# One strided VectorE sum and one transposition in place of eight matmuls, in the expert stage of layer 1

## The chip, the cores and the metric

The program runs on one core of a Trainium2 chip. Its time is the device time of one execution, in microseconds (us). Three executions of the kernel before took 739.33, 740.2 and 741.13 us; the median, 740.2 us, is the time before.

## The reference, cut to what matters

The model is four layers, each an attention part and a feed-forward part, on an input of 16 batches of 128 rows by 128 columns. The change is in the feed-forward part of layer 1 only, a dense mixture of experts:

```python
logits = einsum('bsd,ed->bse', x1, router_w) + router_b          # 8 experts
rw = softmax over the 2 best, spread over the 8 columns           # other columns 0
ye = silu(einsum('bsd,eod->bseo', x1, expert_w) + expert_b)       # all 8 experts are computed
combined = einsum('bse,bseo->bso', rw, ye)                        # the weighted sum
moe_out = einsum('bsd,od->bso', combined, out_w) + out_b
h = rmsnorm(x1 + moe_out, norm_w)
return h + gelu(h @ ff_down_w.T + ff_down_b) @ ff_up_w.T + ff_up_b
```

What the change touches is `combined` and the form in which `out_w` is then applied to it: the next matmul needs `combined` with its features on the partitions, so the sum over the experts has to be transposed.

## The kernel before

The kernel is written engine by engine: for each part of each layer there is a function with the instructions of TensorE, one for VectorE, one for ScalarE and one for GpSimd, in the order in which that engine executes them. No scheduler reorders anything. The engines meet at semaphores: `wait_ge` holds an engine until a semaphore has reached a count, `then_inc` raises one when an instruction is done. An engine that waits holds back everything behind it in its own order.

All 16 batches of the activations lie in SBUF throughout. They are worked through in four groups of four batches (`NG` = 4, `GB` = 4). Layer 1's feed-forward part is a software pipeline over the groups: turn i of the main loop computes the eight expert tiles of group i, finishes group i-1 and i-2, and prepares group i+1 and i+2. In each turn, for each batch b of the group:

- TensorE computes two expert tiles (`expert(i, m)`, lines 1294 and 1296, m = 2b and 2b+1): 128 rows by 512 columns, four experts side by side, in one of three PSUM banks. A bias matmul in bf16 starts the tile and a float32 matmul ends it.
- ScalarE applies SiLU to the tile (line 1044) into one of four buffers `e_ye`.
- VectorE multiplies each of the four experts' columns by that row's weight (`weighted(i, m)`, line 1189, the "weighting" below) into one of four buffers `e_ys`.
- TensorE adds up and transposes in one go (`combined(i, b)`, line 1311): eight float32 matmuls, one per expert, with the identity as the moving operand, accumulated in a quarter of PSUM bank 2.

After the four batches of a group, ScalarE copies the bank to `e_combT` (line 1050), TensorE applies `out_w` (line 1317), and VectorE adds the bias and `x1` and squares (lines 1195 and 1198). The mean square is a matmul (line 1323), its inverse root is on ScalarE (lines 1054 and 1057), the scaling on VectorE (line 1202, `scaled`). Then come the small feed-forward matmuls (lines 1327, 1331 and 1338), the GELU on ScalarE (line 1074), and two updates of the activations on VectorE (lines 1173 and 321).

Beside this the same engines prepare the next groups: the normalised input of group i+2 (VectorE lines 257 to 248 for its statistics, GpSimd line 295 for the root, VectorE line 1151 for `r_shift`, ScalarE line 1066 to apply it), its transposition (TensorE line 309), the convolution's taps (ScalarE line 1032, VectorE lines 1140 and 1141) and its pointwise matmul (TensorE line 1281), SiLU (ScalarE line 1037), `x1` (VectorE line 1157), the router's logits (TensorE line 1286, VectorE lines 1161 to 1164) and the ranking of the experts (VectorE lines 358 to 368 and 1178 to 1181).

VectorE's weightings wait for ScalarE, and from the fifth on also for `l1f_combT_psum`, the count of batches that TensorE has added up, since a buffer of `e_ys` may be written again only then. TensorE's `combined` waits for `l1f_ys`, the count of weightings.

Of the kernel before, what the change touches and what calls it, by code (L numbers as in the profile page):

```python
# [22 lines left out]
ALU = mybir.AluOpType  # L23
# [4 lines left out]
AX_X = mybir.AxisListType.X  # L28

B, S, D = 16, 128, 128  # L30
GB = 4
# [97 lines left out]
def build(nc, x_in, ctx_in, ctxT_in, cell_in, seq_in, imask_in, pack_in, out, layers=LAYERS):  # L129
    with ExitStack() as stack:  # L130
# [69 lines left out]
        def by4(k):  # L200
            return bank[k][:, :].rearrange("p (b s) -> p b s", b=GB)
# [761 lines left out]
        def l1a_pe(pe):  # L963
# [19 lines left out]
            for k in range(NG * GB + 2):  # L983
# [17 lines left out]
        e_max, e_sum, e_rsum = work(GB), work(GB), work(GB)  # L1001
        e_gelu = work(GB, S, p=HID1 + 1)
        e_ye = work(4, 4 * D)
        e_ys = work(4, 4 * D)
        e_combT = work(GB, S)
        assert areas[0] <= AHEAD2
        e_left, e_mid = sb("e_left", [1, E1 * D]), sb("e_mid", [1, E1 * D], BF16)
        e_bias = sb("e_bias", [96, E1 * D], BF16)
        l1f_tap, l1f_conv, l1f_pw_psum, l1f_silu, l1f_x1, l1f_logit_psum, l1f_shift, l1f_exp, \
            l1f_ye_psum, l1f_ye, l1f_ys, l1f_combT_psum, l1f_combT, l1f_out_psum, l1f_sq, \  # L1010
            l1f_ms_psum, l1f_rr, l1f_h, l1f_down_psum, l1f_gelu, l1f_hT_psum, l1f_part = (
                sem(f"l1f_{n}") for n in "tap conv pw_psum silu x1 logit_psum shift exp ye_psum ye ys "
                "combT_psum combT out_psum sq ms_psum rr h down_psum gelu hT_psum part".split())
        NE = 2 * GB

        def l1f_norm_of(i):
# [137 lines left out]
        def l1f_dve(dve, ended):  # L1154
# [28 lines left out]
            def weighted(i, m):  # L1183
                n = i * NE + m
                b, half = divmod(m, 2)
                dve.wait_ge(l1f_ye, n + 1)
                if n >= 4:
                    dve.wait_ge(l1f_combT_psum, n // 2 - 1)
                dve.tensor_tensor(e_ys[:, n % 4, :].rearrange("p (e d) -> p e d", e=4),  # L1189
                                  e_ye[:, n % 4, :].rearrange("p (e d) -> p e d", e=4),  # L1190
                                  bc(e_rw[:, b, 4 * half:4 * half + 4], 4, -D), ALU.mult).then_inc(l1f_ys, 1)

            def mixed(i):
                dve.wait_ge(l1f_out_psum, i + 1)
# [13 lines left out]
            for i in range(NG + 1):  # L1208
                more = i + 1 < NG
                normed_next = i + 2 <= NG and l1f_normed(i + 2)  # L1210
                if i >= 2:
                    first_part(i - 2)
                if i == NG and L2A < layers:
                    l2a_a_dve(dve, 0)
                if i < NG:
                    weighted(i, 0)
                    weighted(i, 1)
                if more:
                    l1f_taps_dve(dve, ended, i + 1)
                if i < NG:  # L1220
                    weighted(i, 2)
                if i >= 2:
                    update_dve(dve, L1F, i - 2, 6)
                if i == NG and L2A < layers:
                    l2a_max_dve(dve, ended, 0)
                if i < NG:
                    weighted(i, 3)
                if i:
                    mixed(i - 1)
                if more:  # L1230
                    x1(i + 1)
                if normed_next:
                    norm_stats_dve(dve, ended, *l1f_norm_of(i + 2))
                if i + 1 == NG and L2A < layers:
                    l2a_const_dve(dve)
                if i == NG and L2A < layers:
                    norm_apply_dve(dve, L2A, 1)
                    l2a_end_dve(dve, ended, 0)
                    l2a_scaled_dve(dve, 0, 0)
                if i < NG:  # L1240
                    weighted(i, 4)
                    weighted(i, 5)
                if normed_next:
                    l1f_nshift_dve(dve, i + 2)
                if more:
                    logits(i + 1)
                if i < NG:
                    weighted(i, 6)
                    weighted(i, 7)
                    if i + 1 == NG and L2A < layers:  # L1250
                        l2a_gates_dve(dve, 0)

                def tail():
                    if i:
                        scaled(i - 1)

                if more:
                    ranks(tail)
                    shares(i + 1)
                else:  # L1260
                    tail()
                if i == 0:
                    for k, w in enumerate(("l3_W1T", "l3_W2T")):
                        last = dve.tensor_reduce(g_sum[:, k, 0:1], W(w), AX_X, ALU.add, apply_absolute_value=True)
                    last.then_inc(l3f_sum, 1)
                if i == NG - 1:
                    if L2A < layers:
                        l2a_forget_dve(dve, 0)
                        norm_stats_dve(dve, ended, L2A, 1)
# [8 lines left out]
        def l1f_pe(pe):  # L1278
# [24 lines left out]
            def combined(i, b):  # L1303
                p = i * GB + b
                if b == 0 and i:
                    pe.wait_ge(l1f_combT, i)
                for e in range(E1):
                    n, at = 2 * p + e // 4, e % 4 * D
                    if at == 0:
                        pe.wait_ge(l1f_ys, n + 1)  # L1310
                    mm = pe.matmul(by4(2)[:, b, :], e_ys[:, n % 4, at:at + D], W("ident"), start=(e == 0), stop=(e == E1 - 1))  # L1311
                mm.then_inc(l1f_combT_psum, 1)

            def mixed(i):
                pe.wait_ge(l1f_combT, i + 1)
# [1397 lines left out]
```

## Time and profile before

| | |
|---|---|
| median of three executions | 740.2 us |
| the profiled execution | 745.74 us, of which 744.0 us are its span |
| mean granted TensorE clock over the span | 0.876 of full speed |
| TensorE matmul (PE) busy | 612.7 us, 82% of the span |
| VectorE (DVE) busy | 510.9 us, 69% |
| ScalarE (ACT) busy | 365.5 us, 49% |
| GpSimd (POOL) busy | 164.1 us, 22% |

The span is what lies between the first and the last instruction; 1.74 us of the profiled execution lie around it. Busy shares are of the whole program, which has eight parts with different limits; the stage of the change is the stretch from about 230 to 327 us. "Idle before" a group of instructions is the time in which its engine stood still just ahead of it, with the instruction that ended the wait. The granted clock of 1.00 is TensorE's 2.4 GHz and 0.50 is 1.2 GHz.

### The profile page before, as it was taken

The page shows a single profiled execution, that of the slowest core. Times are in us where ns is not written, and L with a number is a line of the kernel's source. Part 1 is how long each engine was busy: PE and PEld are TensorE (multiplying, and loading weights), DVE is VectorE, ACT ScalarE, POOL GpSimd, SP SyncE. Part 2 cuts the span into 40 slices and gives each one's busy share as a digit, 9 for nine tenths or more (in the row PEclk, how much of TensorE's full clock was granted, in tenths as well). Part 3 has the DMA queues.
Part 4 walks back from the last instruction along what each step waited for, and adds up shares of the span by engine and source line. Part 5 has one row for each costly group of instructions (what it writes and reads, how often), then busy time and mean ns, then how long its engine had stood idle before and what let it go on. Part 6 is the DMA issues. An engine that isn't in the chain of part 4 may idle for free.

```text
span 744.0 us, 11670 instructions
## 1 busy us (share of the span) xinstructions
PE 612.7 (82%) x4326; PEld 416.4 (56%) x4326; DVE 510.9 (69%) x1163; ACT 365.5 (49%) x855; POOL 164.1 (22%) x171
## 2 busy tenths in 40 slices
PE   4654940499997998989987879999889999999786
PEld 2543410196674665657876445656575666665465
DVE  5787798879986766655656866766645686686253
ACT  4421578380015564555233255655556777767111
POOL 3116100079851016000000022223250011000010
PEclk9865885689998999986555899999999999999799
DMA  9500000000000000000000000000000000000000
GB/s 318 255 0 0 1 0 0 0 1 1 1 1 0 1 0 1 1 1 1 0 1 1 0 0 1 2 1 1 1 1 1 2 2 1 3 2 2 1 28 30
DMA packets 3511, 12.42 MB, mean 17 GB/s; under 512 B 512, under 2 KB 640, under 8 KB 3328
## 3 DMA queue, kind: packets, MB, share of 16 engines
q1 hardware_dynamic: 3456, 11.69, 4.1%
q8 instruction: 34, 0.56, 0.3%
q14 instruction: 21, 0.17, 0.1%
HBM read 10.64 MB, written 1.05 MB: 16 GB/s over the span
## 4 chain that ended last, share of the span: by engine, by line
PE 43%; issue 27%; DVE 23%; ACT 5%; POOL 2%; DVEq 0%; POOLq 0%
PE bank L2000 3%; PE bank L782 3%; PE bank L2357 2%; PE bank L2092 2%; PE bank L2048 2%; PE bank L979 2%; PE bank L2063 2%; PE bank L2081 2%; PE bank L2366 2%; PE bank L801 2%; PE bank L1311 2%; PE bank L1296 2%; PE bank L2002 2%; DVE area L934 1%; PE bank L309 1%
## 5 line engine op out<-in xcount | busy, mean ns | idle before, releaser
L295 POOL TENSOR_TENSOR rstd<-var,minus_half 128x4 f32<-128x4 f32 x28 | 29.5, 1053 | 311.3 <-DVE var L248 311.3
L2243 ACT ACTIVATE area<-bank,area 128x128 f32<-128x128 f32 x256 | 73.1, 398 | 19.3 <-DVE area L2278 19.3
L1986 POOL TENSOR_TENSOR area<-area 128x512 f32<-128x512 f32 x32 | 32.6, 1042 | 81.8 <-DVE area L1909 81.8
L2278 DVE TENSOR_REDUCE area<-bank 128x4 f32<-128x512 f32 x64 | 41.1, 685 | 12.1 <-PE bank L2357 12.0
L1828 ACT ACTIVATE area<-bank,area 128x128 f32<-128x128 f32 x128 | 36.3, 377 | 25.2 <-DVE area L1918 25.2
L882 POOL TENSOR_TENSOR area<-ctx,k_rot 128x512 f32<-128x512 f32 x32 | 40.9, 1315 | 0.0
L2000 PE MATMUL bank<-xnT,pack 128*128 128x512 f32 x64 | 36.4, 669 | 5.1 <-DVE area L1884 2.6
L795 PE MATMUL bank<-onesb,identb 128*128 128x512 bf16 x30 | 8.8, 466 | 34.3 <-ACT area L642 34.3
L979 PEld LDWEIGHTS bank<-area,pack 128*128 128x128 f32 x256 | 30.5, 192 | 11.1 <-DVE area L934 7.7
L2366 PE MATMUL bank<-pack,area 128*128 128x128 f32 x256 | 35.2, 278 | 1.5 <-ACT area L2243 1.1
L2357 PE MATMUL bank<-area 32*128 32x512 f32 x128 | 36.1, 640 | 0.0
L1296 PE MATMUL bank<-pack,area 128*128 128x512 f32 x64 | 34.6, 622 | 0.0
L2366 PEld LDWEIGHTS bank<-pack,area 128*128 128x128 f32 x256 | 28.0, 141 | 11.6 <-issue 6.9
L2284 DVE COPY area<-bank 128x512 f32<-128x512 f32 x32 | 22.0, 689 | 17.9 <-PE bank L2366 14.9
L1311 PEld LDWEIGHTS bank<-pack,area 128*128 128x128 f32 x256 | 30.8, 192 | 6.3 <-issue 6.3
L979 PE MATMUL bank<-area,pack 128*128 128x128 f32 x256 | 31.6, 277 | 3.0 <-DVE area L934 3.0
L1189 DVE TENSOR_TENSOR area<-area 128x512 f32<-128x512 f32 x32 | 22.0, 702 | 16.8 <-ACT area L1044 13.4
L1799 ACT ACTIVATE area<-bank 128x512 f32<-128x512 f32 x28 | 16.2, 600 | 32.3 <-PE bank L2000 23.5
L1884 DVE COPY area<-bank 128x512 f32<-128x512 f32 x20 | 13.7, 690 | 26.4 <-PE bank L2000 18.4
L1044 ACT ACTIVATE area<-bank 128x512 f32<-128x512 f32 x32 | 18.5, 596 | 26.8 <-PE bank L1296 26.7
L1311 PE MATMUL bank<-pack,area 128*128 128x128 f32 x256 | 31.1, 275 | 0.0
L972 PE MATMUL bank<-area,pack 128*128 128x512 f32 x64 | 29.9, 595 | 0.9 <-DVE area L934 0.9
(348 smaller groups left out, 1515.9 us busy)
## 6 DMA issues: line engine op xcount, KB each, us to landing
pack<-in_pack SPq DMA_DIRECT2D x1, 4309.5 KB, 19.8
out<-x_all SPq DMA_DIRECT2D x4, 256.0 KB, 2.2
pack<-in_pack SPq DMA_DIRECT2D x1, 576.0 KB, 10.0
x_all<-in_x SPq DMA_DIRECT2D x2, 256.0 KB, 4.0
area<-in_cell SPq DMA_DIRECT2D x2, 256.0 KB, 4.7
area<-in_seq SPq DMA_DIRECT2D x2, 256.0 KB, 5.4
ctxT<-in_ctxT SPq DMA_DIRECT2D x2, 256.0 KB, 5.4
ctx<-in_ctx SPq DMA_DIRECT2D x2, 256.0 KB, 5.8
```

The costliest lines, as they stand in the source:

```text
L882: pool.tensor_tensor(r_kv[:, n, :].rearrange("p (d h e) -> p d h e", d=DH8, h=8), l1a_half(v, n, False), l1a_half(k, n, True), ALU.mult).t ...
L972: pe.matmul(bank[l1a_bank(t)][:, :], W("causalT"), r_kv[:, n, :], start=True, stop=True).then_inc(l1a_sum_psum, 1)
L979: last = pe.matmul(bank[6 + i % 2][:, b * D:(b + 1) * D], W("ident"), r_m[:, b % 2, :, d * 64:(d + 1) * 64], start=(d == 0), stop=(d == DH ...
L1296: pe.matmul(bank[3 + n % 3][:, :], l1f_x1_of(i)[:, b, :], W("l1_expertT", half * 512, 512), start=False, stop=True)\
L1311: mm = pe.matmul(by4(2)[:, b, :], e_ys[:, n % 4, at:at + D], W("ident"), start=(e == 0), stop=(e == E1 - 1))
L1828: last = act.activation(t_p[:, m % 6, c, :], by4(4 + m % 4)[:, c, :], ACT.Exp, bias=t_nmax[:, m % 4, c:c + 1])
L1986: pool.tensor_tensor(t_p[:, m % 6, :, :], t_p[:, m % 6, :, :], bc(t_g[:, u % 2, half * C2:(half + 1) * C2], C2, -S), ALU.mult).then_inc(l2 ...
L2000: last = pe.matmul(out, w, xnT[:, :, :], start=True, stop=True)
L2243: last = act.activation(c_p[:, m % 4, g, :], by4(4 + m % 4)[:, g, :], ACT.Exp, bias=c_nmax[:, m % 4, g:g + 1])
L2278: dve.tensor_reduce(c_nmax[:, m % 4, :], by4(4 + m % 4), AX_X, ALU.max, negate=True).then_inc(l3a_max, 1)
L2357: pe.matmul(by4(4 + m % 4), c_qT[rows, i % 2, b * S:(b + 1) * S], c_kpad[i % 2][rows, :, b * S:(b + 1) * S], start=False, stop=True).then_ ...
L2366: last = pe.transpose(by4(2 + m % 2)[:, g, :], c_p[:, m % 4, g, :], W("ident"))
```

## The change

The weighting writes its half of a batch's eight weighted experts into one row of 1024 numbers; there are two such rows instead of four rows of 512. A new VectorE operation, `combined`, reads that row with the expert as the innermost axis, so that consecutive reads lie 128 numbers (512 bytes) apart, and writes the sum over the eight experts into one of four new tiles `e_comb` of 128 numbers. TensorE then turns that tile by one transposition instead of eight accumulating matmuls. The weighting no longer waits for TensorE (its row is free again when VectorE's own sum of it is done); the new sum waits for the two weightings and, from the fifth batch on, for the transposition of four batches earlier. On VectorE the sum stands right behind the second weighting of its batch.

```diff
-        e_ys = work(4, 4 * D)
+        e_ys = work(2, 2 * 4 * D)
+        e_comb = work(4, D)
...
                 dve.wait_ge(l1f_ye, n + 1)
-                if n >= 4:
-                    dve.wait_ge(l1f_combT_psum, n // 2 - 1)
-                dve.tensor_tensor(e_ys[:, n % 4, :].rearrange("p (e d) -> p e d", e=4),
+                dve.tensor_tensor(e_ys[:, n // 2 % 2, half * 512:half * 512 + 512].rearrange("p (e d) -> p e d", e=4),
                                   e_ye[:, n % 4, :].rearrange("p (e d) -> p e d", e=4),
                                   bc(e_rw[:, b, 4 * half:4 * half + 4], 4, -D), ALU.mult).then_inc(l1f_ys, 1)
+
+            def combined(i, b):
+                p = i * GB + b
+                dve.wait_ge(l1f_ys, 2 * p + 2)
+                if p >= 4:
+                    dve.wait_ge(l1f_combT_psum, p - 3)
+                dve.tensor_reduce(e_comb[:, p % 4, :], e_ys[:, p % 2, :].rearrange("p (e d) -> p d e", e=E1), AX_X, ALU.add)\
+                   .then_inc(l1f_comb, 1)
...
                 if i < NG:
                     weighted(i, 0)
                     weighted(i, 1)
+                    combined(i, 0)
...
                     weighted(i, 3)
+                    combined(i, 1)
...
                     weighted(i, 5)
+                    combined(i, 2)
...
                     weighted(i, 7)
+                    combined(i, 3)
...
-                for e in range(E1):
-                    n, at = 2 * p + e // 4, e % 4 * D
-                    if at == 0:
-                        pe.wait_ge(l1f_ys, n + 1)
-                    mm = pe.matmul(by4(2)[:, b, :], e_ys[:, n % 4, at:at + D], W("ident"), start=(e == 0), stop=(e == E1 - 1))
-                mm.then_inc(l1f_combT_psum, 1)
+                pe.wait_ge(l1f_comb, p + 1)
+                pe.transpose(by4(2)[:, b, :], e_comb[:, p % 4, :], W("ident")).then_inc(l1f_combT_psum, 1)
```

On VectorE, the first part of turn 1 before (line 1189 is the weighting, 1140 and 1141 the taps, 1195 and 1198 group 0's mixture with its square, 1157 `x1`):

```order
L1189 TENSOR_TENSOR area<-area 128x512 x2
L1140 SCALAR_TENSOR_TENSOR area<-area,pack 128x512
L1141 SCALAR_TENSOR_TENSOR area<-area,pack 128x512
L1189 TENSOR_TENSOR area<-area 128x512 x2
L1195 SCALAR_TENSOR_TENSOR area<-bank,pack,area 128x512
L1198 TENSOR_TENSOR area<-area 128x512
L1157 TENSOR_TENSOR area<-area 128x512
```

The same place after the change (1188 is now the weighting, 1197 the new sum, 1141 and 1142 the taps, 1202 and 1205 the mixture, 1158 `x1`):

```order
L1188 TENSOR_TENSOR area<-area 128x512 x2
L1197 TENSOR_REDUCE area<-area 128x128
L1141 SCALAR_TENSOR_TENSOR area<-area,pack 128x512
L1142 SCALAR_TENSOR_TENSOR area<-area,pack 128x512
L1188 TENSOR_TENSOR area<-area 128x512 x2
L1197 TENSOR_REDUCE area<-area 128x128
L1202 SCALAR_TENSOR_TENSOR area<-bank,pack,area 128x512
L1205 TENSOR_TENSOR area<-area 128x512
L1158 TENSOR_TENSOR area<-area 128x512
```

Behind every second weighting there is one more instruction, and the taps, the mixture and `x1` stand behind it.

On TensorE, the second half of turn 1 before (1281 the pointwise matmul, 1294 and 1296 an expert tile, 1311 the eight accumulating matmuls, 1323 the mean square):

```order
L1281 MATMUL bank<-area,pack 128x512
L1294 MATMUL bank<-e_bias,onesb 128x512
L1296 MATMUL bank<-pack,area 128x512
L1311 MATMUL bank<-pack,area 128x128 x8
L1323 MATMUL bank<-area,pack 128x512
```

The same place after it (1292 the pointwise matmul, 1305 and 1307 an expert tile, 1319 the transposition, 1330 the mean square):

```order
L1292 MATMUL bank<-area,pack 128x512
L1305 MATMUL bank<-e_bias,onesb 128x512
L1307 MATMUL bank<-pack,area 128x512
L1319 MATMUL bank<-pack,area 128x128
L1330 MATMUL bank<-area,pack 128x512
```

Where eight matmuls stood there is one; nothing changes its place.

## Rows read from the trace of the kernel before

**Rows 1.** Turns 0 to 3 and the end: length, busy us of PE, PEld, DVE, ACT, POOL, clock

```profile
232.80:246.35 13.55, 11.82 (x43) 6.34 (x42) 9.25 (x27) 8.44 (x15) 1.33 (x1) 0.80 0.00 1
246.35:266.36 20.01, 20.01 (x109) 13.43 (x108) 15.17 (x41) 11.36 (x20) 1.40 (x1) 1.00 0.01 1
266.36:292.59 26.23, 24.05 (x123) 15.39 (x122) 17.48 (x42) 14.44 (x24) 12.20 (x11) 0.93 0.00 1
292.59:321.18 28.59, 28.05 (x176) 19.99 (x174) 14.83 (x38) 16.52 (x27) 0.00 (x0) 1.00 0.00 1
321.18:326.88 5.70, 4.89 (x35) 3.89 (x35) 3.25 (x14) 3.88 (x7) 1.01 (x1) 1.00 0.00 0
```

**Rows 2.** TensorE in order of time: start, us, engine, line, operation, shape [idle]

```profile
249.66 1.95 PE L1311 MATMUL bank<-pack,area 128*128 128x128 f32 x16
251.45 0.38 PE L1294 MATMUL bank<-e_bias,onesb 96*128 96x512 bf16 x1
...
252.53 0.38 PE L1294 MATMUL bank<-e_bias,onesb 96*128 96x512 bf16 x1
...
255.39 0.60 PE L309 MATMUL bank<-pack,xn 128*128 128x128 f32 x4
255.82 0.38 PE L1294 MATMUL bank<-e_bias,onesb 96*128 96x512 bf16 x1
...
283.16 2.04 PE L1317 MATMUL bank<-area,pack 128*128 128x512 f32 x2 [2.00 <-DVE x_all L321]
...
306.86 1.10 PE L1317 MATMUL bank<-area,pack 128*128 128x512 f32 x2
```

**Rows 3.** VectorE in order of time: the waits of turn 1, and two steps

```profile
248.77 0.19 DVE L1161 TENSOR_TENSOR area<-bank,pack 128x32 f32<-128x32 f32 x1 [2.26 <-PE bank L1286]
249.00 0.19 DVE L1163 TENSOR_REDUCE area<-area 128x4 f32<-128x32 f32 x1
...
250.49 0.69 DVE L1189 TENSOR_TENSOR area<-area 128x512 f32<-128x512 f32 x1 [0.48 <-ACT area L1044]
251.10 0.42 DVE L358 TENSOR_TENSOR area<-area 128x256 f32<-128x256 f32 x1
...
257.57 0.75 DVE L1140 SCALAR_TENSOR_TENSOR area<-area,pack 128x512 f32<-128x512 f32 x1 [0.27 <-ACT area L1032]
...
265.75 0.69 DVE L1189 TENSOR_TENSOR area<-area 128x512 f32<-128x512 f32 x1 [1.25 <-ACT area L1044]
```

**Rows 4.** VectorE's groups by line and shape: busy us, mean ns, idle before

```profile
L693 DVE TENSOR_REDUCE f_amax<-area 128x1 f32<-128x1536 f32 x8 | 14.0, 1752 | 4.0 <-ACT area L654 3.9
...
L834 DVE TENSOR_TENSOR area<-xn,pack 128x256 f32<-128x256 f32 x4 | 5.5, 1378 | 0.0
...
L464 DVE TENSOR_REDUCE w_max<-pack 128x36 f32<-128x1152 f32 x1 | 1.4, 1353 | 0.0
...
L1555 DVE COPY area<-bank 128x8 f32<-128x8 f32 x8 | 1.0, 162 | 0.1
...
L1536 DVE COPY area<-bank 128x16 f32<-128x16 f32 x4 | 0.7, 175 | 0.4 <-PE bank L1670 0.3
```

**Rows 5.** ScalarE in order of time: input of a later group, and SiLU of two tiles

```profile
246.69 1.64 ACT L1066 ACTIVATE xn<-x_all,r_shift,rstd 128x128 f32<-128x128 f32 x4
249.86 0.60 ACT L1044 ACTIVATE area<-bank 128x512 f32<-128x512 f32 x1 [1.54 <-PE bank L1296]
250.48 1.28 ACT L1102 ACT_TABLE_LOAD   x1
...
271.78 0.60 ACT L1054 ACTIVATE area<-bank 128x512 f32<-128x512 f32 x1
272.41 0.63 ACT L1057 ACTIVATE area<-area 128x512 f32<-128x512 f32 x1
```

**Rows 6.** VectorE in order of time: first weightings of turns 0 and 2, their waits

```profile
236.66 1.29 DVE L1189 TENSOR_TENSOR area<-area 128x512 f32<-128x512 f32 x2 [1.81 <-ACT area L1044]
...
277.72 1.29 DVE L1189 TENSOR_TENSOR area<-area 128x512 f32<-128x512 f32 x2 [1.14 <-ACT area L1044]
```

More of the change, by code:

```diff
@@ L1010, in build @@
             l1f_ye_psum, l1f_ye, l1f_ys, l1f_combT_psum, l1f_combT, l1f_out_psum, l1f_sq, \
-            l1f_ms_psum, l1f_rr, l1f_h, l1f_down_psum, l1f_gelu, l1f_hT_psum, l1f_part = (
+            l1f_ms_psum, l1f_rr, l1f_h, l1f_down_psum, l1f_gelu, l1f_hT_psum, l1f_part, l1f_comb = (
                 sem(f"l1f_{n}") for n in "tap conv pw_psum silu x1 logit_psum shift exp ye_psum ye ys "
-                "combT_psum combT out_psum sq ms_psum rr h down_psum gelu hT_psum part".split())
+                "combT_psum combT out_psum sq ms_psum rr h down_psum gelu hT_psum part comb".split())
         NE = 2 * GB
```

## The prediction

> **What bounds the kernel now.** I read the windows first, cut where `r_shift` (line 1151) ends a turn, then the order of time of TensorE and VectorE inside them. In turn 1 TensorE is busy for all of the 20.01 us, VectorE for 15.17 and ScalarE for 11.36; in turns 2 and 3 TensorE is busy 24.05 of 26.23 and 28.05 of 28.59 us [rows 1]. VectorE's idle time is time behind TensorE: in turn 1 it stands 2.26 us for the logits and 0.48, 0.27 and 1.25 us for SiLU results whose matmuls came late [rows 3], 4.26 us in all. So here TensorE's own order sets the end. But the margin is thin: in turns 1 and 2 VectorE lacks only 4.8 and 8.8 us of being full.
>
> **What goes.** The eight accumulating matmuls of a batch take 1.79 us of TensorE's order (249.66 to the next expert at 251.45) [rows 2]. A float32 transposition of the same shape costs 0.11 us: four take 0.43 us (255.39 to 255.82) [rows 2]. Each batch gives back 1.68 us, the 16 batches 26.9 us. A quarter of the stage's TensorE work is gone, and on TensorE alone a turn would take 13 to 20 us.
>
> **What comes.** Sixteen VectorE sums of 1024 numbers each. No row shows one, so it is bounded. Float32 reduces of 1152 and 1536 numbers take 1353 and 1752 ns [rows 4], 1.04 ns a number, so 1024 would take 1.22 us if the stride of 512 bytes costs nothing. Nothing in the rows goes below one number a cycle, so 1.22 is the lower end. The upper end is the dearest strided operation in the trace, line 834, with 1378 ns for 256 numbers read two apart [rows 4]: 5.4 ns a number, 5.5 us a sum. That one runs while GpSimd is busy, which slows its contiguous neighbours as well, so I take it as an end and not as a value. Nearest in kind is line 1555, which copies 8 numbers lying 132 bytes apart out of PSUM in 162 ns, against 175 ns for 16 numbers side by side (line 1536) [rows 4]. Sixteen numbers at 1.04 ns leave 158 ns fixed; 8 at full rate give 167, at half rate 175. It fits the full rate, though from PSUM and on a few ns. I take 1.22 us.
>
> The page Advanced Engine Details and Errata of the Trainium skill (SBUF Cachelines) speaks against this: SBUF is read in lines of 16 bytes, and a pattern with a new line at each access pays a penalty, since two hits on a line are needed to hide the memory's latency. Here every read is a new line. By it the sum below would carry the second rival's price instead of 1.22 us; no run here shows an SBUF read of that stride, and the copy of line 1555, the closest, does not show the penalty.
>
> In VectorE's order a sum costs a little more than its length. The weighting ahead of it must now end and be seen (a dependent pair steps 0.22 us for an operation of 0.19), where an independent follower starts 0.61 us into a weighting of 0.69 [rows 3]. That is 0.08 + 0.03, and the sum's own follower takes 0.08 back: 1.25 us a batch, 20 us in all.
>
> **Turn by turn.** A turn's new length is VectorE's busy time, plus about 0.5 us of gaps too short to count as waits, plus 1.25 us a sum, plus the waits that stay.
> - Turn 0 (13.55 us): 9.65 + 3 x 1.25 + the first weighting's 1.81 us behind ScalarE [rows 6], which no sum covers = 15.2, so +1.65. Its other waits go under the sums.
> - Turn 1 (20.01 us): the logits' wait goes, since TensorE now does them while VectorE sums. One wait takes its place: the eighth SiLU stands behind the 1.64 us that apply `r_shift` [rows 5], and a sum now delays `r_shift`. 0.2 + 1.64 + 0.60 = 2.45 us after it, against the logits and one weighting, 1.35 us: 1.1 us. 15.75 + 5.0 + 1.1 = 21.85, so +1.85.
> - Turn 2 (26.23 us): the same 1.1, and the 1.14 us at the first weighting [rows 6], which is GELU and a table load behind the scaling and moves with it. The stall of TensorE of 2.00 us at line 1317 [rows 2] goes under the second sum. 18.05 + 5.0 + 2.2 = 25.25, so -1.0.
> - Turn 3 (28.59 us), up to the last scaling, five sums: VectorE has no logits and no `x1` here, so it waits for TensorE. From the square on, three expert tiles of 1.08 us [rows 2], the square and the gates with a SiLU are about 6.0 us against 3.75 of its own; then a table load, Ln and Exp (1.28 + 0.60 + 0.63) [rows 5] against 1.9. That is 2.8 us. 15.4 + 6.25 + 2.2 + 2.8 = 26.65, so -1.95.
> - The end (5.70 us): the last eight matmuls stand ahead of the last update. 1.68 less the 0.4 by which VectorE's first update then is late: -1.25.
>
> The sum is -0.7 us. TensorE's 27 us are nearly all spent on VectorE.
>
> **TensorE's clock.** One term is left. With some 13 us of work in a turn of 22 TensorE waits several times for over 2 us: in turn 1 about 4 us for the taps, which now come two sums later; in turn 2 about 3 us for the scaling and 2 for the update. After its 2.00 us stall in turn 2 the pair of line 1317 took 2.04 us, against 1.10 in turn 3 [rows 2]: the granted clock had fallen from 2.4 to 1.2 GHz (turn 2's mean is 0.93, turn 1's 1.00, turn 0's 0.80 [rows 1]). A slow stretch costs where TensorE's next result has no slack. Between taps and sixth expert tile stand four steps of about 1 us, and 2 us of waiting for the square; slow they take 8 instead of 4 and lose 2. In turns 2 and 3 the two matmuls ahead of GELU lose 1 more. So 0 to 2 us in turns 0 and 1, 0 to 3 in turns 2 and 3: 0 to 10 us, and I take the half, 5.
>
> 745.74 - 0.7 + 5 = 750.0 for the profiled execution, which lies 5.5 us above the median of 740.2. The same 4.3 us on the median give 744.5 us.
>
> What is added elsewhere costs nothing: the new wait of the sum for the transposition of four batches earlier is long met, and where the weighting waited for TensorE before, VectorE gains only what the turns above count. GpSimd and the DMA queues get nothing new; the stage has no transfers.
>
> **Rivals.**
> - *Strided reads run at half rate.* Each sum streams 1024 numbers at 2.08 ns: 1.07 us more, 17.0 over 16. Turn 3's waits hide about 1.6, and a busier VectorE leaves TensorE more slack, so the clock's term falls to 2: -0.7 + 17.0 - 1.6 + 2 = +16.7, 757 us. For it: every read goes to another line; against: line 1555. The page named above is this rival's. By line 834's rate it would be 69 us, which I count within this case as far off.
> - *The clock holds.* TensorE is never idle long enough, or is slow only where it has slack: -0.7 to +1, 739.5 to 741. For it: in turn 3 the clock stays at 1.00; against: there TensorE never waits.
> - *The waits I left in go too* (the faster side). If the SiLU behind `r_shift` and the waits for TensorE in turn 3 fall under the sums, 1.1 x 3 + 2.8 = 6 us less, with the clock held: -5 to -6, about 735; half of it 737.5. It decides at the eighth weighting of each turn: no idle ahead of it. For it: VectorE's work of turn 3 is only 14.83 of 28.59 us [rows 1]; against: the order, in which `r_shift` stands ahead of the logits and the seventh weighting alone.
> - *The sum doesn't shorten TensorE's order* because the transposition waits there for VectorE. It does wait, and this is in the turns above; it has no chance of its own.
>
> **Chances.** The forecast 0.42 (its own range 740 to 749), half rate 0.25, clock holds 0.18, faster 0.15. What a measurement can tell from no change is about 0.2%, 738.7 to 741.7. Faster: all of the last and a little of the third, 0.17. Same: most of the third and the low end of the forecast, 0.20. Slower: the rest, 0.63. The range that holds the time 8 in 10 reaches from the middle of the faster case, 737.5, to the middle of the half rate, 757.
>
> **What would show it.** Right: the new line's rows near 1.22 us; VectorE idle for under 3 us in turn 1, none of it for the logits, about 1.1 ahead of the eighth weighting; turn 1 about 22 us long and turn 3 below 28; TensorE's clock below 0.9 in turns 1 to 3, with pairs of 2 us. Rows of about 2.3 us are the half rate. A clock of 1.00 in turns 1 and 2 ends the clock's term, and a turn 1 below 20.5 us says that the waits were wrong.

## The result, and the profile after

The changed kernel takes 754.59 us (median of 4 runs, 752.58 to 755.96) against 740.66 us for the kernel before (4 runs beside it, 739.33 to 744.92): a ratio of 1.0163 with the interval 1.0125 to 1.0202. It is slower. The predicted 744.5 us is missed by 10 us; the time lies in the upper part of the range of 737.5 to 757. A second pair of times, taken later beside the other experiments, says the same: 754.78 against 744.12 us, 1.0165 [1.0124, 1.0205]. The ratios in this document are estimates from all the fast executions, not quotients of the two medians, which would be 1.019 and 1.014 here.

The engines' rows of the page after, and its groups for the sum (line 1197, the new one) and the weighting (line 1188, before 1189). The columns of a group are its busy us and the mean ns of one, then the idle time ahead of it:

```profile
PE 592.9 (79%) x4086; PEld 388.5 (52%) x4086; DVE 540.1 (72%) x1179; ACT 364.5 (48%) x855; POOL 165.0 (22%) x171
...
L1197 DVE TENSOR_REDUCE area<-area 128x128 f32<-128x1024 f32 x16 | 30.4, 1900 | 0.5
...
L1188 DVE TENSOR_TENSOR area<-area 128x512 f32<-128x512 f32 x32 | 21.9, 700 | 10.9 <-ACT area L1045 10.7
```

The sixteen sums are there and take 1900 ns each: neither the 1220 that was taken nor the 2290 of the half rate. VectorE has 30.4 us of new work.

The stage's turns after, cut where `r_shift` (now line 1152) starts, as in [rows 1]: start and end, length, then busy us and instructions of PE, PEld, DVE, ACT and POOL, TensorE's granted clock, and the DMA queues:

```profile
232.79:251.09 18.30, 14.10 (x37) 5.81 (x35) 14.76 (x31) 8.76 (x15) 1.32 (x1) 0.78 0.00 0
251.09:276.22 25.13, 16.97 (x46) 7.28 (x46) 22.50 (x45) 11.24 (x19) 1.39 (x1) 0.86 0.00 0
276.22:304.73 28.51, 20.26 (x60) 9.66 (x60) 24.36 (x47) 14.43 (x23) 12.36 (x11) 0.82 0.00 1
304.73:333.84 29.11, 18.94 (x75) 9.44 (x75) 23.96 (x44) 16.04 (x25) 0.00 (x0) 0.94 0.00 1
333.84:338.44 4.60, 3.26 (x20) 2.21 (x20) 3.24 (x15) 4.37 (x8) 1.01 (x1) 1.00 0.00 0
```

Set beside [rows 1], the reader sees the limit change sides. In turn 1 TensorE was busy for all of 20.01 us and VectorE for 15.17; now VectorE is busy for 22.50 of 25.13 us and TensorE for 16.97. In turns 1 to 3 TensorE's busy time fell though its clock was lower; in turn 0 it has fewer instructions (37 for 43) and a longer busy time. All the same each turn is longer than before: by 4.75, 5.12, 2.28 and 0.52 us. Only the end is shorter, by 1.10. The stage takes 105.65 us instead of 94.08, +11.57.

The profiled executions differ by less, 753.4 against 744.0 us of span, +9.4. The missing 2 us lie in a stage that the change doesn't touch, the one that follows. Between the first and the last operation of its line 1544 (1551 after the change) the windows of before and of after, in this order, read:

```profile
332.30:408.40 76.10, 66.74 (x383) 56.36 (x381) 45.19 (x139) 28.75 (x92) 3.02 (x3) 0.54 0.00 1
```

```profile
343.90:417.90 74.00, 64.18 (x383) 54.61 (x381) 45.14 (x139) 28.59 (x92) 3.02 (x3) 0.57 0.00 1
```

The instructions are the same ones; the granted clock is 0.54 and 0.57. In the other profiles of this study this stretch took 74.0 to 74.4 us, but 78.3 and 78.2 in those of contig and contig_warm below, so I compare the changed stage by its own turns, and whole kernels by the ratio of many runs alone.

VectorE in order of time across turn 1 after (start, us, engine, line, operation, shape, and in brackets the idle time and what ended it):

```profile
251.09 0.15 DVE L1152 SCALAR_TENSOR_TENSOR r_shift<-mean,rstd 128x4 f32<-128x4 f32 x1
251.16 0.18 DVE L1162 TENSOR_TENSOR area<-bank,pack 128x32 f32<-128x32 f32 x1
...
253.43 0.69 DVE L1188 TENSOR_TENSOR area<-area 128x512 f32<-128x512 f32 x1 [1.04 <-ACT area L1045]
254.16 1.87 DVE L1197 TENSOR_REDUCE area<-area 128x128 f32<-128x1024 f32 x1
255.95 0.41 DVE L358 TENSOR_TENSOR area<-area 128x256 f32<-128x256 f32 x1
...
273.67 0.69 DVE L1188 TENSOR_TENSOR area<-area 128x512 f32<-128x512 f32 x1 [0.86 <-ACT area L1045]
```

Of the waits in [rows 3] the 2.26 us for the logits are gone (line 1162 follows `r_shift` without one). In their place stands 1.04 us ahead of the eighth weighting, for the SiLU (line 1045) that ScalarE does behind `r_shift`'s application. Another 0.86 us stand ahead of the sixth weighting. The sum starts 0.04 us behind the weighting's end, and its follower 0.08 us before the sum's end.

TensorE in order of time after, its long waits in turns 1 and 2:

```profile
259.21 1.12 PE L1324 MATMUL bank<-area,pack 128*128 128x512 f32 x2 [0.20 <-ACT area L1051]
...
265.55 2.08 PE L1292 MATMUL bank<-area,pack 128*128 128x512 f32 x2 [5.22 <-DVE area L1142]
...
283.61 1.92 PE L1334 MATMUL bank<-area,pack 128*32 128x512 f32 x2 [4.77 <-DVE area L1209]
...
294.74 1.33 PE L1324 MATMUL bank<-area,pack 128*128 128x512 f32 x2 [3.19 <-DVE x_all L321]
```

A pair that takes 1.12 us behind a wait of 0.20 us takes 2.08 and 1.92 us behind waits of 5.22 and 4.77 us: the granted clock had fallen from 2.4 to 1.2 GHz. Behind the 3.19 us a pair took 1.33. In turn 1 the steps from the taps to the sixth expert tile ran slow, and the 0.86 us above follow from it. What VectorE pays in turn 2 is one row, the first update: the matmul of line 1334 and the transpositions of line 1338 ahead of it ran at the slow clock:

```profile
286.69 0.75 DVE L1174 SCALAR_TENSOR_TENSOR x_all<-bank,tg,x_all 128x512 f32<-128x512 f32 x1 [1.24 <-PE bank L1338]
```

So two suspects are in view: the sum's extra 0.68 us, sixteen times, and the clock.

### The profile page after: what moved, and what is told of

Its sections match the earlier page's. It is cut to its first block, busy times and chain, and to the rows that moved or that the text cites. A ratio compares the mean times of both kernels' runs of the same rounds, so it can differ in the third digit from the quotient of the medians.

```text
span 753.4 us, 11195 instructions
## 1 busy us (share of the span) xinstructions
PE 592.9 (79%) x4086; PEld 388.5 (52%) x4086; DVE 540.1 (72%) x1179; ACT 364.5 (48%) x855; POOL 165.0 (22%) x171
## 4 chain that ended last, share of the span: by engine, by line
PE 40%; issue 26%; DVE 26%; ACT 4%; POOL 2%; DMA 1%; SPq 1%; DVEq 0%; POOLq 0%; ACTq 0%
PE bank L2007 3%; PE bank L782 3%; PE bank L972 2%; PE bank L2364 2%; PE bank L979 2%; PE bank L2099 2%; DVE area L1197 2%; PE bank L2055 2%; PE bank L2070 2%; PE bank L2088 2%; PE bank L2373 2%; PE bank L801 2%; PE bank L2009 2%; DVE area L1188 1%; PE bank L1709 1%
## 5 line engine op out<-in xcount | busy, mean ns | idle before, releaser
L1307 PE MATMUL bank<-pack,area 128*128 128x512 f32 x64 | 38.1, 680 | 0.0
L2373 PE MATMUL bank<-pack,area 128*128 128x128 f32 x256 | 35.2, 278 | 1.5 <-ACT area L2250 1.1
L2373 PEld LDWEIGHTS bank<-pack,area 128*128 128x128 f32 x256 | 28.0, 141 | 11.6 <-issue 6.9
L972 PE MATMUL bank<-area,pack 128*128 128x512 f32 x64 | 31.6, 625 | 0.9 <-DVE area L934 0.9
L1806 ACT ACTIVATE area<-bank 128x512 f32<-128x512 f32 x28 | 16.2, 600 | 32.3 <-PE bank L2007 23.5
L1197 DVE TENSOR_REDUCE area<-area 128x128 f32<-128x1024 f32 x16 | 30.4, 1900 | 0.5
L265 DVE TENSOR_SCALAR xn<-x_all,mean,rstd 128x128 f32<-128x128 f32 (+1 forms) x80 | 22.7, 348 | 10.2 <-POOL rstd L295 10.2
L309 PE MATMUL bank<-pack,xn 128*128 128x128 f32 x96 | 18.7, 327 | 14.3 <-DVE xn L265 12.8
L1188 DVE TENSOR_TENSOR area<-area 128x512 f32<-128x512 f32 x32 | 21.9, 700 | 10.9 <-ACT area L1045 10.7
## 6 DMA issues: line engine op xcount, KB each, us to landing
pack<-in_pack SPq DMA_DIRECT2D x1, 576.0 KB, 10.5
```

Source lines behind the costliest of these rows:

```text
L972: pe.matmul(bank[l1a_bank(t)][:, :], W("causalT"), r_kv[:, n, :], start=True, stop=True).then_inc(l1a_sum_psum, 1)
L1197: dve.tensor_reduce(e_comb[:, p % 4, :], e_ys[:, p % 2, :].rearrange("p (e d) -> p d e", e=E1), AX_X, ALU.add)\
L1307: pe.matmul(bank[3 + n % 3][:, :], l1f_x1_of(i)[:, b, :], W("l1_expertT", half * 512, 512), start=False, stop=True)\
L2373: last = pe.transpose(by4(2 + m % 2)[:, g, :], c_p[:, m % 4, g, :], W("ident"))
```

## The experiments

The theory: the sum is slow because its reads lie 512 bytes apart in SBUF, and that, with TensorE's clock, is the whole loss; without the two the stage is as long as before. Its rivals: the form of the operation (a view of four dimensions, many short reduces of 8) is slow whatever the stride; or the waits were forecast wrongly and the loss is VectorE's order itself; or the clock takes most.

The table gathers the turns of the profiled executions (us, cut as above), and the ratio to the kernel before in runs on the same chip, where several were timed. After_again is a second profile of the changed kernel.

| kernel | turn 0 | turn 1 | turn 2 | turn 3 | end | stage | ratio [95%] |
|---|---|---|---|---|---|---|---|
| before | 13.55 | 20.01 | 26.23 | 28.59 | 5.70 | 94.08 | 1 |
| after | 18.30 | 25.13 | 28.51 | 29.11 | 4.60 | 105.65 | 1.0163 [1.0125, 1.0202] |
| after_again | 16.91 | 24.40 | 27.68 | 29.67 | 5.90 | 104.56 | 1.0165 [1.0124, 1.0205] |
| contig | 15.52 | 21.74 | 26.71 | 27.37 | 5.69 | 97.03 | 1.0065 [1.0027, 1.0103] |
| warm | 16.95 | 24.48 | 26.95 | 28.68 | 5.79 | 102.85 | 1.0134 [1.0091, 1.0178] |
| contig_warm | 14.88 | 21.74 | 25.53 | 26.50 | 5.57 | 94.22 | 1.0021 [0.9992, 1.0049] |
| tree | 16.03 | 23.58 | 28.45 | 28.14 | 5.86 | 102.06 | 1.0086 [1.0056, 1.0115] |
| half | 15.22 | 20.99 | 24.24 | 26.80 | 4.81 | 92.06 | 0.9967 [0.9937, 0.9997] |
| lastgroup | 15.22 | 20.01 | 25.36 | 26.62 | 6.78 | 93.99 | 1.0010 [0.9975, 1.0045] |
| mixed | 13.56 | 20.98 | 24.57 | 27.25 | 5.83 | 92.19 | 0.9974 [0.9946, 1.0002] |
| late | 13.54 | 20.01 | 27.97 | 26.09 | 4.81 | 92.42 | 0.9977 [0.9950, 1.0004] |

Each row is one profiled execution, and the same code doesn't repeat to better than a us or two. After and after_again differ by 1.39 us in turn 0, 1.30 at the end and 1.09 over the stage; turn 0 with the code of before took 13.55, 13.54 and 15.22 us (before, late, lastgroup). Turns 0 and 1 of after_again, beside the 0.78 and 0.86 of after's clock:

```profile
232.57:249.48 16.91, 12.51 (x36) 5.12 (x34) 14.66 (x31) 8.77 (x15) 1.32 (x1) 0.86 0.00 0
249.48:273.88 24.40, 16.88 (x46) 7.76 (x46) 22.50 (x45) 11.57 (x19) 1.39 (x1) 0.86 0.00 0
```

**A ladder of strides.** Each batch's sum gets another stride, from 1 to 128 numbers (4 to 512 bytes), twice over; the operation, its count and its 128 results of eight summands stay, in a view of one dimension more. Only at 128 does it add what belongs together.

```
-  dve.tensor_reduce(e_comb[:, p % 4, :], e_ys[:, p % 2, :].rearrange("p (e d) -> p d e", e=E1), AX_X, ALU.add)
+  k = 2 ** (p % 8)
+  dve.tensor_reduce(e_comb[:, p % 4, :].rearrange("p (a k) -> p a k", k=k),
+                    e_ys[:, p % 2, :].rearrange("p (a e k) -> p a k e", e=E1, k=k), AX_X, ALU.add)
```

> The changed kernel, but the sum of batch p reads its 1024 numbers with the eight summands 2^(p mod 8) numbers apart (1, 2, 4 ... 128), so that each stride occurs twice; only at 128 is the sum the right one. Theory (the sum is long because its reads are strided): about 1.22 us at a stride of 1 and 1.90 us at 128, with a step somewhere between. Rival (the form is what costs: eight summands for each of 128 results): about 1.90 us at every stride.

VectorE in order of time, the first eight sums of the ladder (strides of 4, 8, 16, 32, 64, 128, 256 and 512 bytes):

```profile
239.61 1.22 DVE L1198 TENSOR_REDUCE area<-area 128x128 f32<-128x1024 f32 x1
...
243.51 1.22 DVE L1198 TENSOR_REDUCE area<-area 128x128 f32<-128x1024 f32 x1
...
248.17 1.96 DVE L1198 TENSOR_REDUCE area<-area 128x128 f32<-128x1024 f32 x1
...
253.12 1.98 DVE L1198 TENSOR_REDUCE area<-area 128x128 f32<-128x1024 f32 x1
...
261.25 1.86 DVE L1198 TENSOR_REDUCE area<-area 128x128 f32<-128x1024 f32 x1
...
265.79 1.90 DVE L1198 TENSOR_REDUCE area<-area 128x128 f32<-128x1024 f32 x1
...
273.34 1.90 DVE L1198 TENSOR_REDUCE area<-area 128x128 f32<-128x1024 f32 x1
...
278.24 1.90 DVE L1198 TENSOR_REDUCE area<-area 128x128 f32<-128x1024 f32 x1
```

There is one step, between 8 and 16 bytes, from 1.22 to 1.96 us, and beyond it nearly nothing happens. The second eight read 1.22, 1.22, 1.97, 1.99, 1.86, 1.89, 1.91 and 1.90. The form of the operation is cleared: with reads side by side it runs at the 1.22 us that [rows 4] gave. This is where the Trainium skill's page Advanced Engine Details and Errata (SBUF Cachelines) stands: lines of 16 bytes, of which at least two hits are needed to cover the memory's latency. Two float32 numbers 8 bytes apart share such a line, two 16 bytes apart don't, and the trace puts the step at just that place.

**Contiguous reads in every sum.** The stride alone is taken away. The sum then adds eight neighbouring columns instead of the eight experts, so this kernel, and contig_warm below, leave the mixture out and serve for the time alone.

```
-  ... e_ys[:, p % 2, :].rearrange("p (e d) -> p d e", e=E1), AX_X, ALU.add)
+  ... e_ys[:, p % 2, :].rearrange("p (d e) -> p d e", e=E1), AX_X, ALU.add)
```

> The changed kernel with the sum reading eight neighbouring numbers for each result (which sums the wrong numbers); everything else as changed. Theory (my sum was right but for the length of the strided read): 1.22 us a sum, 0.68 us less on each of the 16, and the forecast's time, about 744.5 us, ratio 1.005. Rival (the sum's place in the order and TensorE's clock cost more than I gave them): the sum is 1.22 us but the ratio stays above 1.010. Second rival (the form costs): 1.90 us a sum and a ratio of 1.016.

The sum's group and the windows of turns 1 and 2:

```profile
L1197 DVE TENSOR_REDUCE area<-area 128x128 f32<-128x1024 f32 x16 | 19.5, 1220 | 0.5
```

```profile
249.19:270.93 21.74, 15.44 (x48) 7.07 (x46) 19.86 (x46) 11.25 (x19) 1.39 (x1) 0.92 0.00 0
270.93:297.64 26.71, 20.05 (x62) 9.70 (x60) 22.18 (x46) 14.43 (x23) 12.89 (x11) 0.81 0.00 1
```

All sixteen sums take 1220 ns, the stage falls from 105.65 to 97.03 us, and the ratio to 1.0065 [1.0027, 1.0103], where the forecast (744.5 against 740.2) had 1.0058. The stride cost 8.6 us of the stage (7.5 with the second profile of after): 0.68 us by 16 is 10.9, and I put the difference down to waits. That the ratio meets the forecast's is in part luck: the stage is 2.95 us above before where the forecast had 4.3, and the untouched stretch named above took 78.3 us here against 76.1.

**TensorE kept busy in its waits.** Full-width matmuls into a bank whose content nobody reads are put where TensorE would stand idle; the sums stay strided (warm), or are contiguous as well (contig_warm).

```
+  def kept_busy(i, n):
+      pe.wait_ge(l1f_silu, i + 1)
+      for _ in range(n):
+          pe.matmul(bank[1][:, :], W("l1_pwT"), W("l1_expertT", 0, 512), start=True, stop=True)
...
+  if i < NG:
+      kept_busy(i, 5)                  # contig_warm: 4
...
+  if i == 1:
+      kept_busy(i, 2)
...
+  kept_busy(i, (4, 6, 3, 2)[i])        # contig_warm: (2, 4, 2, 1)
```

> The changed kernel with idle TensorE kept busy by matmuls into a PSUM bank that is free there and that nobody reads: 4, 6, 3 and 2 ahead of the mixture of turns 0 to 3, 5 ahead of the scaled matmul of turns 2 and 3, 2 ahead of the last transposition of group 0. Theory (low clock costs a part): TensorE shows no pairs of 2 us in the stage, and the time falls by 2 to 4 us, ratio 1.011 to 1.014. Rival (TensorE has slack wherever it is slow): ratio 1.016 as without them, or above where a filler is late.

> The sum on neighbouring numbers (as in the experiment before) and TensorE kept busy by somewhat fewer fillers (2, 4, 2, 1; 4; 2). Theory: what is left is the turns' sum without the clock's term, -0.7 to +1 us, ratio 0.999 to 1.001. Rival (the clock's 5 us are not there): no difference to the sum on neighbouring numbers without fillers, within 0.2%.

Turns 1 and 2 of warm (its turns 0 and 3 have 0.90 and 1.00), and the whole stage of contig_warm:

```profile
249.27:273.75 24.48, 20.72 (x62) 9.47 (x62) 22.59 (x45) 11.24 (x19) 1.39 (x1) 1.00 0.00 1
273.75:300.70 26.95, 23.30 (x76) 10.93 (x76) 24.00 (x46) 14.32 (x23) 12.57 (x11) 1.00 0.00 0
```

```profile
233.78:248.66 14.88, 13.35 (x40) 6.35 (x38) 12.63 (x31) 8.88 (x15) 1.32 (x1) 0.81 0.00 1
248.66:270.40 21.74, 18.46 (x58) 8.72 (x58) 19.85 (x45) 11.24 (x19) 1.39 (x1) 1.00 0.00 1
270.40:295.93 25.53, 23.11 (x74) 10.90 (x73) 21.82 (x46) 14.32 (x23) 12.54 (x11) 0.93 0.00 0
295.93:322.43 26.50, 21.39 (x86) 10.55 (x85) 20.63 (x42) 16.06 (x26) 0.00 (x0) 1.00 0.00 1
322.43:328.00 5.57, 4.70 (x20) 3.55 (x20) 3.25 (x14) 4.97 (x8) 1.01 (x1) 0.70 0.00 0
```

In warm the clock holds in turns 1 to 3, and the stage is 2.80 us shorter than in after, 1.71 shorter than in after_again. In whole kernels the ratio goes from 1.0163 to 1.0134, which their intervals don't tell apart; the turns have to carry this reading. With contiguous sums the same cover gives 97.03 - 94.22 = 2.81 us. Both edits together bring the stage to 94.22 us, 0.14 from before's 94.08, and the kernel to 1.0021 [0.9992, 1.0049], where 0.999 to 1.001 was expected. The two costs add about as they should: the stride is 7.5 or 8.6 us without the cover and 8.6 with it (102.85 - 94.22).

One place repeats in every profile. VectorE's wait ahead of the first update (line 1174) in turns 2 and 3 is 1.24 and 0.87 us in after, 0.76 and 1.13 in after_again, and 1.25 twice in contig; in warm and contig_warm it is gone. Turn 2 of warm:

```profile
283.05 0.75 DVE L1174 SCALAR_TENSOR_TENSOR x_all<-bank,tg,x_all 128x512 f32<-128x512 f32 x1
```

So about 2 us of the clock's price are shown there. Turn 1 is not clearly shorter for a full clock: 24.48 us in warm at 1.00 against 24.40 in after_again and 25.13 in after, both at 0.86, and 21.74 in contig_warm at 1.00 against 21.74 in contig at 0.92. What is left of the 2.8 lies within the spread of single profiles.

**The stride moved from the reads to the writes.** The weighting writes its result so that the sum reads contiguously; its own writes then lie 32 bytes apart. The theory here, that only reads pay, failed.

```
-  dve.tensor_tensor(e_ys[:, n // 2 % 2, half * 512:half * 512 + 512].rearrange("p (e d) -> p e d", e=4),
+  dve.tensor_tensor(e_ys[:, n // 2 % 2, :].rearrange("p (d e) -> p e d", e=E1)[:, 4 * half:4 * half + 4, :],
...
-  ... e_ys[:, p % 2, :].rearrange("p (e d) -> p d e", e=E1), AX_X, ALU.add)
+  ... e_ys[:, p % 2, :].rearrange("p (d e) -> p d e", e=E1), AX_X, ALU.add)
```

> The changed kernel with the stride moved from the sum's reads to the weighting's writes: the row holds the eight experts of a column side by side, so the weighting writes 8 numbers (32 bytes) apart and the sum reads neighbours. Theory (only reads beyond two numbers apart are slow): the weighting stays at 0.69 us and the sum takes 1.22, span about 5 us under the changed kernel's. Rival (writes pay as well): the weighting goes to about 1.0 us, twice per batch, and the sum's gain is gone.

The two groups:

```profile
L1188 DVE TENSOR_TENSOR area<-area 128x512 f32<-128x512 f32 x32 | 33.2, 1084 | 7.2 <-ACT area L1045 7.1
...
L1197 DVE TENSOR_REDUCE area<-area 128x128 f32<-128x1024 f32 x16 | 19.5, 1220 | 0.5
```

Sixteen sums win 10.9 us and 32 weightings lose 0.384 us each, 12.3 in all (the stage is 104.82 us, between after_again and after). Writes pay for a stride too; one execution took 754.23 us, where the kernel before had a median of 745.29. The numbers of a batch are made expert by expert and summed across experts, so with one reduce for the sum one of the two has to stride.

**Sums without any stride.** Three contiguous additions (512, 256 and 128 numbers) halve the eight experts to four, two and one; the transposition stays one. A table `SUM` says for each batch what is done: 2 is this, 1 is the first addition alone with four accumulating matmuls behind it, 0 the eight matmuls of before. With 1 and 0 TensorE reads the row itself, and the weighting waits for it again before it writes the row anew (not shown in the cut).

```
+  ys = e_ys[:, p % 2, :]
+  if SUM[p] == 1:
+      dve.tensor_tensor(ys[:, 0:512], ys[:, 0:512], ys[:, 512:1024], ALU.add).then_inc(l1f_comb, 1)
+      return
-  dve.tensor_reduce(e_comb[:, p % 4, :], ...
+  ended(dve.tensor_tensor(ys[:, 0:512], ys[:, 0:512], ys[:, 512:1024], ALU.add))
+  ended(dve.tensor_tensor(ys[:, 0:256], ys[:, 0:256], ys[:, 256:512], ALU.add))
+  dve.tensor_tensor(e_comb[:, p % 4, :], ys[:, 0:128], ys[:, 128:256], ALU.add).then_inc(l1f_comb, 1)
...
+  tree:      SUM = [2] * 16
+  half:      SUM = [1] * 16
+  lastgroup: SUM = [0] * 12 + [2] * 4
+  mixed:     SUM = [1] * 12 + [2] * 4
+  late:      SUM = [0] * 7 + [1] * 9
```

> The change's idea without its stride: VectorE sums the eight experts of every batch by three contiguous additions of 512, 256 and 128 numbers, TensorE transposes once. Theory (VectorE's order sets the turns, and each sum costs what it adds there): 0.69 + 0.42 + 0.29 us and the waits between them, about 1.5 us a sum, between the sum on neighbouring numbers (1.22) and the strided one (1.90), so a ratio of about 1.009 to 1.012. Rival (three instructions hide better than one): at or under the 1.0065 of the sum on neighbouring numbers.

Its three groups:

```profile
L1206 DVE TENSOR_TENSOR area<-area 128x512 f32<-128x512 f32 x16 | 11.5, 720 | 0.5
L1207 DVE TENSOR_TENSOR area<-area 128x256 f32<-128x256 f32 x16 | 7.1, 442 | 0.5
L1208 DVE TENSOR_TENSOR area<-area 128x128 f32<-128x128 f32 x16 | 5.0, 309 | 0.6
```

They are 1.47 us together, and the kernel stands at 1.0086 [1.0056, 1.0115], between contig and after, as a sum between 1.22 and 1.90 us should (1.009 to 1.012 was expected). Beside it the changed kernel was timed once more:

> The changed kernel itself, on the same chip and beside the same runs of the kernel before as the two below. Theory: the stage is 11 to 12 us longer than before, ratio 1.014 to 1.017. Rival (the first comparison was of unlike executions): under 1.012.

It gave the 1.0165 named above, and a stage 10.5 us above before's where 11 to 12 was expected. The tree is faster than the strided reduce by about 0.8%, with intervals that don't meet.

**Half of the work on each engine.** The first addition goes to VectorE (0.72 us), four of the eight matmuls stay on TensorE.

> Shared work: VectorE adds the two halves of a batch's row (one contiguous addition of 512 numbers, 0.69 us), TensorE adds up and transposes the remaining four pieces by four matmuls (half of 1.79 us). Theory (in turn 1 VectorE and TensorE both have about 16 to 17 us of work in 20, so a share of each fits both): turns 1 to 3 are 0 to 3 us shorter each and turn 0 the same, about -5 us, ratio 0.993. Rival (any addition put on VectorE ahead of the taps costs the turn what it takes): ratio 1.000 or above.

The windows of turns 1 to 3:

```profile
249.24:270.23 20.99, 18.13 (x76) 10.96 (x75) 17.85 (x46) 11.37 (x19) 1.40 (x1) 0.92 0.00 1
270.23:294.47 24.24, 20.42 (x98) 12.35 (x98) 19.98 (x47) 14.45 (x23) 12.34 (x11) 1.00 0.00 0
294.47:321.27 26.80, 22.24 (x112) 13.54 (x110) 18.09 (x43) 16.08 (x26) 0.00 (x0) 0.94 0.00 1
```

TensorE and VectorE are now nearly level (18.13 and 17.85, 20.42 and 19.98 us busy), and the stage is 92.06 us, 2.0 below before. The medians are 742.6 and 745.29 us, the ratio 0.9967 [0.9937, 0.9997]: the one version whose interval stays below the kernel before, if only just. It is half of the gain expected (0.993): turn 1 is 0.98 us longer than before instead of shorter, and turn 0 was met in its longer form (15.22 us; 13.56 in mixed, whose code is the same up to group 3).

**The form chosen batch by batch.** Three more tables, shown above, keep the eight matmuls or their half in the early batches and take more off TensorE in the later ones, where it was fullest.

> The kernel before for groups 0 to 2; for group 3 alone VectorE sums the eight experts by three contiguous additions (about 1.45 us) and TensorE transposes once. Theory (turn 3 is TensorE's, VectorE has 13 us to spare there): turn 3 and the end are 4 to 5 us shorter, turns 0 to 2 unchanged, ratio 0.994. Rival (TensorE's order in turn 3 only waits elsewhere, for the update and the square): under 1.5 us, ratio 0.998 to 1.000.

> Both: the halves added on VectorE for groups 0 to 2, the full contiguous sum for group 3. Theory: the gains of the two add up but for group 3's share of the first, about -7 us, ratio 0.990. Rival (the clock falls where TensorE is given slack): not below the better of the two alone.

> The halves added on VectorE only from batch 7 on (the last batch of group 1 to the end), where TensorE had 24 to 28 us of work in a turn; before that the kernel before. Theory: turns 0 and 1 as before, turns 2 and 3 about 2 us shorter each, ratio 0.994 to 0.996, and 1 us better than with the halves added everywhere. Rival (the clock gives it back): 0.997 or above.

None is below half: 1.0010 [0.9975, 1.0045], 0.9974 [0.9946, 1.0002] and 0.9977 [0.9950, 1.0004], where 0.994, 0.990 and 0.994 to 0.996 were expected. Mixed and late can't be told from half. Each gains where it was meant to (lastgroup's turn 3 goes from 28.59 to 26.62 us, late's to 26.09) and loses elsewhere. In lastgroup the end grows from 5.70 to 6.78 us. TensorE at the end of the stage, in lastgroup and then the rows of before that answer:

```profile
321.53 1.91 PE L1353 MATMUL bank<-area,pack 128*32 128x512 f32 x2 [2.20 <-DVE area L1219]
...
325.42 2.04 PE L1364 MATMUL bank<-pack,area 33*128 33x128 f32 x8
```

```profile
321.99 1.04 PE L1327 MATMUL bank<-area,pack 128*32 128x512 f32 x2 [1.17 <-DVE area L1202]
...
325.69 1.16 PE L1338 MATMUL bank<-pack,area 33*128 33x128 f32 x8
```

With one transposition instead of eight matmuls ahead of it TensorE waits 2.20 us for the last scaling instead of 1.17, and comes out at 1.2 GHz: 1.91 against 1.04 us and 2.04 against 1.16, right on the path that sets the end. In late the same happens in turn 2, where TensorE now waits 2.74 us for the update:

```profile
284.63 2.04 PE L1343 MATMUL bank<-area,pack 128*128 128x512 f32 x2 [2.74 <-DVE x_all L321]
286.47 1.91 PE L1302 MATMUL bank<-area,pack 128*128 128x512 f32 x2
```

Turn 2 takes 27.97 us there, against 24.24 in half, whose windows show 1.00 in this turn, although TensorE waits 2.36 us at the same place and the pair behind it takes 1.10: the length of a wait alone doesn't say whether the clock falls. Lastgroup's turn 0 takes 15.22 us with the code of before. The pairs behind the taps show where, in lastgroup and then in before:

```profile
240.72 1.18 PE L1302 MATMUL bank<-area,pack 128*128 128x512 f32 x2 [2.15 <-DVE area L1143]
...
242.12 1.92 PE L1317 MATMUL bank<-pack,area 128*128 128x512 f32 x2
```

```profile
240.01 1.12 PE L1281 MATMUL bank<-area,pack 128*128 128x512 f32 x2 [0.77 <-DVE area L1141]
...
241.19 1.02 PE L1296 MATMUL bank<-pack,area 128*128 128x512 f32 x2
```

The code is the same; in lastgroup the wait is longer and the expert's pair came out at 1.2 GHz. So the two lengths of turn 0 are a matter of the clock in that execution, and no gain or loss is claimed from them.

## Why the prediction was right or wrong

**What TensorE gives back: right.** TensorE no longer fills turns 1 and 2, its busy time is below VectorE's there although its clock is lower, and nearly all that was given back went to VectorE, as the sum of turns said. The order without strided reads and with the clock held is contig_warm:

| us | turn 0 | turn 1 | turn 2 | turn 3 | end | stage less before |
|---|---|---|---|---|---|---|
| forecast | 15.2 | 21.85 | 25.25 | 26.65 | 4.45 | -0.7 |
| contig_warm | 14.88 | 21.74 | 25.53 | 26.50 | 5.57 | +0.14 |

Four of the five are within 0.4 us. The end is not: its clock was 0.70 there, and with 1.00 it took 4.60 in after. The working by turns (busy time, 1.25 us a sum, the waits that stay) held, within the spread of single profiles.

**The sum's length: wrong, and most of the miss.** The step took 1.22 us where 1.90 was measured. It cost 8.6 us of the 11.57 that the stage lost; the whole parts as +0.14 for the order, +2.8 for the clock and +8.6 for the stride (7.5 of 10.48 by after_again). The error has a place: between ends of 1.22 and 5.5 us the choice was made by line 1555 [rows 4], a copy of 8 numbers out of PSUM, in which the full and the half rate lie 8 ns apart. Such a row could not decide the rate of 1024 reads from SBUF. The sentence of the Trainium skill named there spoke of the very memory and pattern, and the ladder bears its rule out. That the kernel would be slower was forecast, but for the clock's 5 us; most of what came is the stride, the rival of the half rate, and the range held the time because its upper end was that rival's.

**The half rate: the right mechanism at too high a price.** This rival, which the prediction calls the second although it stands first in its list, gave 2.29 us a sum and 757 us. The penalty measured is 0.68 us and not 1.07: without the 0.158 us fixed, the streamed part goes from 1.06 to 1.74, a factor of 1.64. It is no greater at 512 bytes than at 16. With 0.25 this case was nearer to the outcome than the forecast with 0.42.

**The clock: right in kind, too dear.** 5 us were taken out of 0 to 10; covering the waits gave 1.7 to 2.8 us back. TensorE did fall to 1.2 GHz behind its waits (2.08 and 1.92 us for pairs, as announced), and the clock was 0.86 and 0.82 in turns 1 and 2. In turn 3 it was 0.94 in after and 0.88 in after_again, where a value below 0.9 was expected. The place that repeats is the first update in turns 2 and 3, about 1 us in each; the forecast had 1 us in each for the matmuls ahead of GELU (line 1334). The 2 us that it gave to the steps between the taps and the sixth expert tile came as 0.86 us in turn 1 of after, and not at all in turn 1 of after_again: there the slow pairs came ahead of something VectorE had not yet reached.

**The waits.** The logits' wait gone: right. 1.1 us at the eighth weighting: 1.04 in turns 1, 2 and 3, right. About 1.1 us at the first weighting of turns 2 and 3: 0.81, nearly. The waits for TensorE in turn 3, forecast as 2.8 us up to the last scaling: 1.67 at one weighting in after; in contig_warm, with the short sums that the forecast counted on, 1.67 and 0.78 at two weightings and 0.53 at the scaling, 2.98, about right. So the faster rival, by which these waits would go under the sums, fell: each eighth weighting still waits.

**What was to be seen.** Of the signs listed the sum's rows near 1.22 us (1.90), turn 1 near 22 us (25.13) and turn 3 below 28 (29.11) were wrong, all three by the same step: contig has 1.22, 21.74 and 27.37. VectorE idle under 3 us in turn 1 was right (25.13 - 22.50 = 2.63). "The clock holds" was wrong for turns 1 and 2, with 0.86 and 0.82.

## What to carry to other kernels

Before work is moved to VectorE, look at the distance between the numbers it will read or write: here everything from 16 bytes on took 1.86 to 1.99 us instead of 1.22, and three contiguous additions were better than one strided reduce. When two engines are within a few us of each other in a turn, moving all of a job only changes which of them is the limit; moving half of it levelled them and was the only version whose interval, if only just, stayed below the kernel before. And an engine that is relieved of work waits more often: read the granted clock and the first pair behind each wait, since a part of the gain can be given back there. Profile the same kernel twice before a difference of a us or two between single turns is read.

## What the runs showed of the hardware that was not expected

- The price of a stride is one step and not a slope: 1.22 us at 4 and 8 bytes, 1.96 to 1.99 at 16 and 32, 1.86 to 1.91 from 64 to 512.
- Strided writes pay too: 512 numbers written 32 bytes apart took 1084 ns instead of 700.
- Matmuls whose results nobody reads, put into TensorE's waits, raised the granted clock of turn 1 from 0.86 to 1.00 without making that turn clearly shorter (24.48 us, against 24.40 and 25.13), and took away about 1 us of waiting ahead of the first update in each of turns 2 and 3.
- The same code took 13.55 or 15.22 us in turn 0, as TensorE's expert pair behind the taps ran at 2.4 or 1.2 GHz (1.02 or 1.92 us).
- A stage with unchanged instructions took 74.0 us in one profiled execution and 76.1 in another, at granted clocks of 0.57 and 0.54; differences of single profiles over the whole span carry that with them.
